# Value and output biases: ScalarE writes them into emptied PSUM banks in place of one-row products

## What was changed

For value groups 1 to 3 and for output tiles 3 to 15 the bias product goes. ScalarE writes the bias into the bank, as soon as the last reader of the bank has ended, from a copy of the bias spread over all 128 partitions (`BVB`, `BRW`), and all products of the tile add to it (`start=False`). TensorE waits for that write. `BVB` lies where the norm's weights `LN2W` and `LN2B` lie, so these are loaded later, once the last value tile has its bias; `BRW` is loaded as 128 rows in place of 2. Value group 0 and output tiles 0 to 2 keep their one-row products.

```diff
+    BVB = at("BVB", E, BF16, pos[0])
     LN2W = const("LN2W", D, BF16)
@@ gpsimd
-            g.dma_start(out=LN2W[:, :], in_=ln2w_h).then_inc(ln2_s, 16)
-            g.dma_start(out=LN2B[:, :], in_=ln2b_h).then_inc(ln2_s, 16)
+            g.dma_start(out=BVB[:, :], in_=bv_h.broadcast_to([128, E])
+                        ).then_inc(bvb_s, 16)
...
-            for r in range(2):
-                g.dma_start(out=BRW[32 * r:32 * r + 1, :], in_=bo_h
-                            ).then_inc(bo_s, 16)
+            g.dma_start(out=BRW[:, :], in_=bo_h.broadcast_to([128, D])
+                        ).then_inc(bo_s, 16)
...
             g.dma_start(out=WOL[:, :], in_=wo_h[3]).then_inc(wo3_s, 16)
+            g.wait_ge(vseed_s, 48)
+            g.dma_start(out=LN2W[:, :], in_=ln2w_h).then_inc(ln2_s, 16)
+            g.dma_start(out=LN2B[:, :], in_=ln2b_h).then_inc(ln2_s, 16)
@@ tensor, v_pair
-                if pr == 0:
-                    if k == 0:
-                        pe.wait_ge(wv_s[gr], 16)
-                        if gr:
-                            pe.wait_ge(lkvev_s, 2 * gr)
-                    if gr or k:
-                        pe.wait_ge(vev_s, 16 * gr + 4 * k)
+                if k == 0 and pr == 0:
+                    pe.wait_ge(wv_s[gr], 16)
+                if gr:
+                    pe.wait_ge(vseed_s, 16 * (gr - 1) + 4 * k + 2 * pr + 2)
+                elif pr == 0:
+                    if k:
+                        pe.wait_ge(vev_s, 4 * k)
                     for tt in range(4):
                         rw = 32 * tt
                         pe.matmul(bank(tt), ONES[rw:rw + 1, :],
-                                  BV[rw:rw + 1, gr * 512:(gr + 1) * 512],
+                                  BV[rw:rw + 1, 0:512],
                                   start=True, stop=False)
@@ tensor, wo_tile
                 elif t >= 3:
-                    pe.wait_ge(zev_s, t - 2)
+                    pe.wait_ge(oseed_s, t - 2)
                 ps = PP[t % 3]
-                for nh in range(2):
-                    pe.matmul(ps[:, nh * 512:(nh + 1) * 512],
+                if t < 3:
+                    for nh in range(2):
+                        pe.matmul(ps[:, nh * 512:(nh + 1) * 512],
...
@@ scalar
+            def v_seed(gr, k, tt):
+                if k:
+                    a.wait_ge(vev_s, 16 * gr + 4 * k + tt - 3)
+                elif tt < 2:
+                    a.wait_ge(lkvev_s, 2 * gr)
+                a.activation(out=bank(tt),
+                             in_=BVB[:, gr * 512:(gr + 1) * 512], func=ident
+                             ).then_inc(vseed_s, 1)
...
                                  in_=bank(tt), func=AF.Silu
                                  ).then_inc(vev_s, 1)
+                    if gr and k < 3 and tt:
+                        v_seed(gr, k + 1, tt - 1)
+                if gr and k < 3:
+                    v_seed(gr, k + 1, 3)
...
+                if gr == 0:
+                    a.wait_ge(bvb_s, 16)
+                if gr < 3:
+                    for tt in range(4):
+                        v_seed(gr + 1, 0, tt)
                 g0, g1, g2 = GATE_FILL[gr]
@@ scalar, ln_step, behind the copy ZT
+                    if i == 0:
+                        a.wait_ge(bo_s, 16)
+                    if i < NT - 3:
+                        a.wait_ge(zev_s, i + 1)
+                        a.activation(out=PP[i % 3][:, :], in_=BRW[:, :],
+                                     func=ident).then_inc(oseed_s, 1)
```

More of the change, by code:

```diff
@@ L275, in build_nc @@
     brw_s = sm("ld_v_bias")
+    bvb_s = sm("ld_v_bias_all")
     bo_s = sm("ld_out_bias")
@@ L323, in build_nc @@
     vev_s = sm("v_out")
+    vseed_s = sm("v_bias_in_psum")
+    oseed_s = sm("out_bias_in_psum")
     gev_s = sm("gate_out")
@@ L615, in v_pair @@
                             w[:, c * 512:(c + 1) * 512],
-                            start=False, stop=c == ND - 1)
+                            start=False, stop=c == ND - 1,
+                            skip_group_check=gr > 0)
                     m.then_inc(vmm_s, 1)
@@ L681, in wo_tile @@
                 elif t >= 3:
-                    pe.wait_ge(zev_s, t - 2)
+                    pe.wait_ge(oseed_s, t - 2)
                 ps = PP[t % 3]
-                for nh in range(2):
-                    pe.matmul(ps[:, nh * 512:(nh + 1) * 512],
[L686 to L689, removed]
+                if t < 3:
+                    for nh in range(2):
+                        pe.matmul(ps[:, nh * 512:(nh + 1) * 512],
+                                  ONES[32 * nh:32 * nh + 1, :],
+                                  BRW[32 * nh:32 * nh + 1,
+                                      nh * 512:(nh + 1) * 512],
+                                  start=True, stop=False)
                 for ei in range(16):
@@ L696, in wo_tile @@
                                       wo_at(ei)[:, nh * 512:(nh + 1) * 512],
-                                      start=False, stop=ei == 15)
+                                      start=False, stop=ei == 15,
+                                      skip_group_check=t >= 3)
                 m.then_inc(womm_s, 1)
@@ L801, in _ @@
             pe.wait_ge(wo_s, 48)
-            pe.wait_ge(bo_s, 32)
+            pe.wait_ge(bo_s, 16)
             wo_tile(0)
```

## What the kernel has to compute

```python
x = _ln(_layernorm(x), ln1_w, ln1_b)
qk = _silu(x @ Wqk.T + bqk)
v = _silu(x @ Wv.T + bv)            # 2048 tokens x 2048, bv added before the silu
...
gate = _silu(x @ Wg.T + bg)
out = gate * (quad_out + lin_out)   # attention within groups of 64, and linear attention
out = out @ Wo.T + bo               # 2048 tokens x 1024, bo added before the norm
attn = _ln(out, ln2_w, ln2_b)
x = x0 + _layernorm(attn)
x = x + _layernorm(ffn(_layernorm(x)))   # quantised weights, 1024 -> 4096 -> 1024, LoRA terms
```

## Baseline

| | before |
|---|---|
| device time, median of 3 runs | 964.65 us (962.05 to 965.54) |
| time of the profiled execution | 963.46 us |
| its span (slowest core, core 5) | 961.9 us |
| TensorE busy | 926.3 us, 96% |
| VectorE busy | 499.9 us, 52% |
| ScalarE busy | 321.6 us, 33% |
| TensorE, 64 one-row products of the value bias | 6.3 us busy |
| TensorE, 32 one-row products of the output bias | 6.2 us busy |
| 150 to 340 us, with the value groups 1 to 3: TensorE, VectorE, ScalarE busy | 190.00, 88.05, 52.77 us |
| 347 to 473 us, with the out projection: TensorE, VectorE, ScalarE busy | 124.33, 101.81, 56.45 us |
| in it, ScalarE's copy of a 128x1024 tile from PSUM (`ZT`) | 1.19 us |
| in it, ScalarE idle before the next tile's step (from 417.07 us) | 2.76 us |
| ScalarE's copy of a 128x512 value bank (`V`) | 0.60 us |
| load of the last output weights (`WOL`, issued at 338.12 us) to landing | 9.4 us |
| first statistics of the out projection on VectorE | from 354.75 us |

### One profiled run, no edit

How to read it: one execution, slowest core, us unless ns; L and a number is a source line. 1 busy time by engine, 2 the same in 40 slices (tenths; PEclk the granted TensorE clock), 3 DMA queues, 4 the chain that set the end, 5 groups by cost and what they waited for, 6 DMA issues and landing times.

```text
span 961.9 us, 13487 instructions; the slowest of 8 cores (956.2 to 961.9 us)
## 1 busy us (share of the span) xinstructions
PE 926.3 (96%) x4864; PEld 421.6 (44%) x4864; DVE 499.9 (52%) x853; ACT 321.6 (33%) x438; POOL 101.5 (11%) x127
## 2 busy tenths in 40 slices
PE   2989999999999999999999999999999999999996
PEld 1444444444444444344434444444444444444443
DVE  7788665606606448788986667404214433112212
ACT  3766642232232222455663233012104233311011
POOL 4110000000000000444450000001000000000000
PEclk9999999999999999999999999999999999999999
DMA  8834667677844593457689778703014443001111
GB/s 202 191 117 120 177 172 205 186 173 160 255 112 153 67 148 96 107 112 135 135 201 294 259 237 257 250 1 132 34 66 158 138 152 112 1 26 40 66 66 45
DMA packets 53410, 133.63 MB, mean 139 GB/s; under 512 B 21600, under 2 KB 22240, under 8 KB 51808
## 3 DMA queue, kind: packets, MB, share of 16 engines
q1 hardware_dynamic: 43104, 97.14, 34.1%
q0 software_dynamic: 9952, 35.48, 17.4%
q10 hardware_dynamic: 288, 0.14, 0.1%
HBM read 134.66 MB, written 12.58 MB: 153 GB/s over the span
## 4 chain that ended last, share of the span: by engine, by line
PE 83%; DVE 10%; DMA 3%; issue 2%; ACT 1%; DVEq 0%; SPq 0%; ACTq 0%
PE PP L837 22%; PE PP L877 22%; PE PP L612 10%; PE PP L629 10%; PE PP L695 5%; PE PP L642 3%; DMA STG<-x 3%; DVE ST L1186 3%; PE PP L661 3%; DVE ST L1188 2%; PE PP L888 1%; PE PP L668 1%; PE PP L854 1%; DVE ZT L1449 1%; PE PP L866 1%
## 5 line engine op out<-in xcount | busy, mean ns | idle before, releaser
L837 PE MATMUL PP<-Y,WB 128*128 128x512 bf16 x1024 | 228.4, 381 | 2.1 <-ACT H L1118 2.1
L877 PE MATMUL PP<-WPJ,H 128*128 128x512 bf16 x840 | 185.4, 379 | 0.0
L837 PEld LDWEIGHTS PP<-Y,WB 128*128 128x128 bf16 x1024 | 98.0, 98 | 124.4 <-issue 12.0
L877 PEld LDWEIGHTS PP<-WPJ,H 128*128 128x128 bf16 x840 | 81.9, 98 | 99.7 <-issue 1.3
L1118 ACT ACTIVATE H<-PP,COLS,QS 128x1024 bf16<-128x1024 f32 x64 | 73.6, 1200 | 144.0 <-PE PP L854 143.9
L1379 DVE TENSOR_SCALAR STG<-STG,QS 128x1024 f32<-128x1024 f32 x96 | 72.7, 757 | 85.7 <-PE PP L837 72.2
L1186 DVE BATCH_NORM_STATS2 ST<-PP 128x6 f32<-128x512 f32 x31 | 21.5, 694 | 152.9 <-PE PP L899 141.0
L1350 DVE TENSOR_TENSOR U<-PP,U 128x512 bf16<-128x512 f32 x64 | 42.8, 691 | 97.9 <-ACT U L999 65.3
L1333 DVE TENSOR_REDUCE MXP<-STG 128x1 f32<-128x1024 f32 x64 | 75.7, 1212 | 14.3 <-DMA STG<-wpj 9.2
L991 ACT ACTIVATE V<-PP 128x512 bf16<-128x512 f32 x64 | 37.4, 595 | 91.6 <-PE PP L612 91.6
L999 ACT ACTIVATE U<-PP,COLS 128x512 bf16<-128x512 f32 x64 | 43.9, 686 | 63.2 <-PE PP L629 62.9
(11 more groups left out here) (161 smaller groups left out, 1021.6 us busy)
## 6 DMA issues: line engine op xcount, KB each, us to landing
STG<-wfc SPq DMA_DIRECT2D x96, 512.0 KB, 4.8
STG<-wpj SPq DMA_DIRECT2D x64, 512.0 KB, 5.4
STG<-x SPq DMA_DIRECT2D x16, 512.0 KB, 9.2
out<-OUT POOLq DMA_DIRECT2D x15, 512.0 KB, 3.0
XB<-x POOLq DMA_DIRECT2D x16, 256.0 KB, 5.2
scr_x<-XB POOLq DMA_DIRECT2D x16, 256.0 KB, 3.6
X2T<-scr_x POOLq DMA_DIRECT2D x16, 256.0 KB, 4.1
WA<-wv POOLq DMA_DIRECT2D x2, 1024.0 KB, 14.6
```

Source lines behind the costliest of these rows:

```text
L837: m = pe.matmul(ps[:, nh * 512:(nh + 1) * 512], WF[:, (o1 % 4) * 1024 + c * 128: (o1 % 4) * 1024 + (c + 1) * 128], y_at(h, c, nh * 512, 51 ...
L877: pe.matmul(ps[:, nh * 512:(nh + 1) * 512], H[:, f * 1024 + i * 128: f * 1024 + (i + 1) * 128], wpj_at(f)[:, nh * 512:(nh + 1) * 512], sta ...
```

## On the chip

The kernel now needs 0.83% less time.

The kernel takes 956.5 us after the change (median of 4 runs, 954.89 to 956.9) against 964.5 us before (median of 4): a ratio of 0.9917, with a 95% interval of 0.9901 to 0.9934. It is 8.1 us faster. Some executions, of the kernel before too, ran with one die at a lower clock and took up to 19% longer; all times here leave them out. The profiled execution took 954.89 us, its span is 953.3 us on core 5.

What follows compares the result with a forecast made beforehand. TensorE was taken to bound value groups 1 to 3 and the out projection. Gains of 5.0 + 5.4 less 0.8 and 1.0 lost made 8.6 us, so 956.0 us was predicted, range 952.5 to 962.

Steps and rivals of the forecast that it cites:

- Value and output terms: TensorE's queue: 12 sets of four one-row products go from value tiles, 5.0 us; 13 bias pairs from output tiles, 5.4 us.
- ScalarE's writes are free: Value and output tiles: no wait expected for ScalarE's bias writes, about 0.6 us per bank and 1.2 us per tile.
- The step that was mis-sized: Later out projection: VectorE, with quantising between, falls behind by some 2 us, mostly slack; 1 us taken as lost.
- Tile 5: Out projection: tile 5 already waits 1.67 us for VectorE's gating; the 0.8 us of tiles 3 and 4 turn into that wait.
- The way to slower: Norm weights queued behind the last output weights land late; VectorE stalls, TensorE waits at lowered clock, some 12 us; slower 0.05.

## Afterwards

### Why the prediction was right, and where its sum was off

The forecast was 956.0 us, 8.6 us less than before, and 956.5 us were measured, 8.1 us less.

**The main cause.** TensorE was the limit in both stages and its queue lost the one-row products. Each set of four for a value tile had held it 0.43 us, 12 sets, 5.20 us in the stretch of value groups 1 to 3 (192.04 to 186.84 us). Each pair for an output tile had cost 0.43 us, which took the distance of tiles from 7.33 to 6.90 us, and the out projection from 124.33 to 119.29 us. With the same products left out and nothing in their place the kernel took 956.6 us, so what was put in their place adds nothing that the times can tell.

**Value and output terms.** The forecast read 5.0 and 5.4 us off the starts of product groups in the timeline. Both held: 5.20 us for the value tiles; for the output tiles 13 pairs, some 5.5 us, of which tile 5's longer wait takes 0.44 us at once.

**ScalarE's writes are free.** It was forecast that no product would wait for a write. None did: a bank took 0.60 us, a tile 1.03 us (1.2 us had been taken), and TensorE has no wait on either on any core. The kernel without any writes is no faster (956.6 against 956.5 us). By the Trainium skill, page "ScalarE: Activation LUTs", section "What ACT_TABLE_LOAD costs", an instruction with immediate scale and bias takes 186 ns and 0.833 ns per column, an estimate of 0.61 and 1.04 us for these two; the trace agrees.

**The step that was mis-sized: VectorE "falls behind by some 2 us; most of it is slack, I take 1 us as lost".** It fell behind by 3.4 us, and 3.1 us were lost. The forecast saw that VectorE's step leaves 0.50 us per tile (7.34 us between the statistics of two tiles, 6.84 us of work). That holds for tiles 6 and 7. From there on every second step is longer, 8.2 us, with the quantising of weights in three of them and the making of scales in one, and from the statistics of tile 7 to those of the last VectorE took 60.05 us in both kernels, more than the 58.67 us that TensorE needed for its last eight tiles even before. The change shortened TensorE's part to 55.35 us and left VectorE's as it was. So VectorE is 4.97 us behind at the start of lora1, where it had been 1.56 us behind. ScalarE does the norm step of the last tile and then lora1's copy, so TensorE waits 2.45 us for that copy, where it had not waited, and another 0.6 us more at the next wait, for ScalarE's `H` (2.7 us for 2.1 us). The forecast did not say to which wait its slack was counted, and it does not name the copy of lora1's result. That VectorE is the cause is shown by taking two of its passes away, the norm's weight and bias on the attention output. With VectorE full, the output half makes the stretch behind the output tiles longer, from 19.87 to 23.27 us; with these passes gone it is 18.54 us with the output half and without it, the wait for lora1's copy is gone, and the whole change takes 948.7 us.

**Tile 5.** Forecast: the 0.8 us of tiles 3 and 4 turn into wait for VectorE's gating. On four cores the wait grew by 0.44 us (1.67 to 2.11 us); on the other four it reached 2.9 to 3.3 us.

**The halves do not add up, which was not forecast.** The value tiles alone gave 956.9 us and the output tiles alone 960.6 us; the sum of both gains is 11.2 us, and together they give 8.1 us. The value half alone gains more than its 5.20 us: by the means of the eight cores the out projection and the stretch behind it lost 1.9 us as well, mostly because fewer cores ran at the lower clock behind a wait. The output half, put on top of it, takes the out projection from 124.82 to 121.00 us and the stretch behind from 19.89 to 23.29 us, 0.4 us in all: it brings the lower clock back on three more cores and adds the wait for lora1's copy. With VectorE relieved the output half is worth 4.9 us by the times (953.6 against 948.7 us) and 5.3 us by the stretches. Why the value half alone meets the lower clock less often is not settled: the wait at tile 5 was as long as before on seven of eight cores (1.68 us), and the cores of one run differ in it.

**The way to slower came true only in small.** The forecast named late norm weights as the way to 968 us. Their load did collide with that of the last output weights: on core 5 those landed late enough for a wait of 1.03 us, and on two of eight cores the first statistics waited for the norm weights last (VectorE idle for 6.95 and 7.86 us before them, 6.57 us on the others). VectorE also waited for the weights that it quantises next, here on core 4:

```profile
358.33 0.75 DVE L1416 TENSOR_SCALAR STG<-STG,QS 128x1024 f32<-128x1024 f32 x1 [2.23 <-DMA STG<-wfc]
```

In the three kernels that load the norm weights early (before, output tiles alone, no bias) no core waits before this step; here all eight do, 0.18 to 2.23 us. On four cores the statistics of the second tile came 9.4 to 10.2 us after those of the first, and not 8.6 to 8.9 us; these are the cores with 2.9 to 3.3 us of wait at tile 5. The whole is small, some 0.6 us of the mean out projection (121.00 us, against 120.35 us with the output tiles alone), but core 5, the slowest in the profiled execution, has 122.97 us. That the load is the cause of these delays is read from this comparison; the whole change with an early load was not run.

### What to carry to other kernels

A bias along the free dimension need not cost TensorE anything: an engine with room can write it into the emptied bank, and its price on the critical path is read from the distance of product groups with and without it, not from the busy time. Before counting such a gain, set the next engine's step beside TensorE's new step; where the two meet (6.90 and 6.84 us here, and 8.2 us in VectorE's longer steps), further gain goes into waits unless that engine is relieved too, and the first copy behind the stage that stands in the late engine's line is where it shows. The Trainium skill, page "PSUM — Partial Sum Buffer", section "The four PSUM rules", warns that a product without `start` adds to such a write only where an earlier product has left the element marked as written, since ScalarE's write does not mark it; the change is made only for banks that products have filled before, and as both biases are zero in these inputs no run here shows what a non-zero one would do.

### What was not expected of the hardware

The same wait has two prices. On cores 1 and 0 of the kernel after, output tile 5 behind the same wait; start us, length us:

```profile
384.82 3.61 PE L706 MATMUL PP<-WOX,U 128*128 128x512 bf16 x16 [2.11 <-DVE U L1387]
```

```profile
384.70 5.30 PE L706 MATMUL PP<-WOX,U 128*128 128x512 bf16 x16 [2.11 <-DVE U L1387]
```

On core 0 part of the 16 products ran at 1.2 GHz, on core 1 all at 2.4 GHz (granted clock 0.68 and 1.00 of full speed from 384.7 to 390.1 us): 1.7 us, nearly as much as the wait itself. Before, this befell six of eight cores behind a wait of 1.67 us.

VectorE's product of two SBUF tensors, 0.69 us in other steps, took 3.08 us in the step in which GpSimd's queue came free and began its adds:

```profile
376.91 3.08 DVE L1483 TENSOR_TENSOR ZT<-ZT,LN2W 128x1024 bf16<-128x1024 bf16 x1
...
377.27 2.15 POOL L536 TENSOR_TENSOR XB<-XB,OL 128x1024 bf16<-128x1024 bf16 x1
```

It lies on the way to the gating that tile 5 waits for. This is not new with the change: in the kernel before the add of `LN2B`, 0.69 us elsewhere, took 2.55 to 2.58 us there on all eight cores. The Trainium skill, page "SBUF — State Buffer", section "Who interferes with whom", says that a VectorE instruction with two SBUF inputs contends with a GpSimd one that reads SBUF; these two rows agree. Two inputs are not needed for such a delay, though: on core 4 of the same execution a scalar operation on 128x2 elements, 0.17 us elsewhere, took 2.31 us beside the same add:

```profile
377.76 2.31 DVE L1447 TENSOR_SCALAR VR<-MV 128x2 f32<-128x2 f32 x1
...
377.90 2.14 POOL L536 TENSOR_TENSOR XB<-XB,OL 128x1024 bf16<-128x1024 bf16 x1
```

So which VectorE instruction meets the start of GpSimd's add decides how much is lost, and the wait was longest (3.3 us) on the two cores on which it was this one.
